# The identity and the matrix of ones begin at another place mod 128 bytes, in a graph network of four layers on eight cores

## The edit

The declarations of ident, ones, bias, neg_half, eps and root_of_one move. ident and ones come behind cols (64 bytes a partition) and bias (16 bytes), and so begin at 96 mod 128 instead of at 0. The tiles between their old place and their new one lie 1,024 bytes lower, and those behind bias's old place, at the end, keep theirs or move by multiples of 128 bytes. No instruction changes but for addresses.

```diff
         late_raw, late_sum = sb("late_raw", [P, LATE, P]), sb("late_sum", [P, L2 + 1, P])
-        ident, ones = sb("ident", [P, P]), sb("ones", [P, P])
         u_raw, w_raw = sb("u_raw", [P, RAW_U, P]), sb("w_raw", [P, RAW_W, P])
         qk_raw = sb("qk_raw", [P, 2, P])
         w_sum = sb("w_sum", [P, 3, P])
 
         cols = sb("cols", [P, 16])
+        bias = sb("bias", [P, 4])
+        ident, ones = sb("ident", [P, P]), sb("ones", [P, P])
+        neg_half = sb("neg_half", [P, C])
+        eps, root_of_one = sb("eps", [P, 1]), sb("root_of_one", [P, 1])
         w_hi, w_lo = sb("w_hi", [P, QK + 1, P], F32R), sb("w_lo", [P, QK + 1, P], F32R)
...
         deg = sb("deg", [P, 7, C])
-        bias = sb("bias", [P, 4])
-        neg_half = sb("neg_half", [P, C])
-        eps, root_of_one = sb("eps", [P, 1]), sb("root_of_one", [P, 1])
         stats, moments = per_unit("stats", [P, HC, 6]), per_unit("moments", [P, HC, 2])
```

## What the kernel has to compute

```python
x = _layernorm(x + gated(x, adj, 5))        # five gated steps: adj @ h, then z, r and the candidate
x = _layernorm(x + chebyshev(x, adj))       # relu of hops over adj, times Theta1
x = _layernorm(x + attention(x, adj))       # exp(8*tanh(QK'/sqrt(128)/8)) * adj, row sums divided out
x = _layernorm(x + laplacian(x, adj))       # two hops over the scaled Laplacian
# one gated step:
m = einsum('nm,bmd->bnd', adj, h); av = concat([m, m])
u3 = h @ u3_w.T + u3_b
z = sigmoid(av @ w3_w.T + w3_b + u3); r = sigmoid(av @ w4_w.T + w4_b + u3)
h = (1 - z) * h + z * tanh(av @ w5_w.T + w5_b + ((r * h) @ u5_w.T + u5_b))
# x is (16, 512, 128) fp32, adj (512, 512) fp32
```

## Where the time went without the edit

| | before |
|---|---|
| time, median of 3 | 137.46 us (137.45 to 138.01) |
| profiled execution: time, span of the slowest core | 138.3 us, 136.6 us |
| spans of the eight cores | 135.0 to 136.6 us |
| mean granted TensorE clock, by core | 0.991 to 1.000 |
| PE busy | 129.3 us, 95% |
| weight loads (PEld) busy | 127.1 us, 93% |
| DVE, ACT, POOL busy | 100.0, 91.9, 51.2 us |

### Profiler output for the unedited kernel

How to read it: one execution, slowest core, us unless ns; L and a number is a source line. 1 busy time by engine, 2 the same in 40 slices (tenths; PEclk the granted TensorE clock), 3 DMA queues, 4 the chain that set the end, 5 groups by cost and what they waited for, 6 DMA issues and landing times.

```text
span 136.6 us, 3062 instructions; the slowest of 8 cores (135.0 to 136.6 us)
## 1 busy us (share of the span) xinstructions
PE 129.3 (95%) x1072; PEld 127.1 (93%) x1072; DVE 100.0 (73%) x337; ACT 91.9 (67%) x242; POOL 51.2 (38%) x69
## 2 busy tenths in 40 slices
PE   6969999999999999999999999999999999999950
PEld 6849999999999999999999999999999999999950
DVE  0349999598998679787999799076795989613682
ACT  3647799797787787889976674534599696645100
POOL 1000002978520458659395434842220253610000
PEclk9999999999999999999999999999999999999997
DMA  4999810000000340000000000000000000000022
GB/s 113 181 261 300 284 38 5 0 5 0 0 0 5 23 54 0 5 0 2 2 0 5 2 0 0 5 0 0 0 7 0 0 0 0 5 0 0 5 77 77
DMA packets 3423, 4.99 MB, mean 37 GB/s; under 512 B 592, under 2 KB 1744, under 8 KB 3408
## 3 DMA queue, kind: packets, MB, share of 16 engines
q1 hardware_dynamic: 3408, 4.79, 13.6%
HBM read 4.26 MB, written 0.53 MB: 35 GB/s over the span
## 4 chain that ended last, share of the span: by engine, by line
PE 86%; DMA 5%; DVE 4%; ACT 1%; SPq 1%; issue 1%; DVEq 0%; ACTq 0%
PE bank L570 10%; PE bank L563 10%; PE bank L564 10%; PE bank L542 7%; PE bank L547 7%; PE bank L543 7%; PE bank L537 6%; DMA At_f<-adjT 5%; PE bank L626 5%; PE bank L742 5%; PE bank L662 3%; PE bank L663 3%; DVE x_nat L1039 2%; PE bank L730 2%; PE bank L731 1%; PE bank L732 1%
## 5 line engine op out<-in xcount | busy, mean ns | idle before, releaser
L1125 POOL TENSOR_TENSOR t_lo<-hT,t_hi 128x256 fp32r<-128x256 f32 x16 | 11.8, 743 | 34.9 <-ACT t_hi L794 34.9
L1129 POOL TENSOR_TENSOR rstd<-rstd,neg_half 128x2 f32<-128x2 f32 x12 | 8.5, 707 | 21.6 <-DVE rstd L1033 21.5
L563 PE MATMUL bank<-adjT_hi,n_hi 128*128 128x256 f32 x64 | 16.4, 282 | 0.0
L564 PE MATMUL bank<-adjT_lo,n_hi 128*128 128x256 f32 x64 | 16.3, 280 | 0.0
L960 DVE TENSOR_TENSOR n_lo<-bank,n_hi 128x256 fp32r<-128x256 f32 x24 | 9.9, 418 | 7.0 <-ACT n_hi L794 6.8
L794 ACT ACTIVATE n_hi<-bank 128x256 fp32r<-128x256 f32 x24 | 9.2, 383 | 5.0 <-PE bank L663 2.8
L570 PE MATMUL bank<-adjT_hi,n_lo 128*128 128x256 f32 x64 | 12.2, 282 | 0.0
L563 PEld LDWEIGHTS bank<-adjT_hi,n_hi 128*128 128x128 f32 x64 | 12.1, 189 | 0.0
L564 PEld LDWEIGHTS bank<-adjT_lo,n_hi 128*128 128x128 f32 x64 | 12.1, 189 | 0.0
L542 PE MATMUL bank<-m_hi,w_hi 128*128 128x256 f32 x40 | 12.0, 303 | 0.0
L960 DVE TENSOR_TENSOR q_lo<-bank,q_hi 128x256 fp32r<-128x256 f32 x24 | 10.1, 420 | 1.9 <-ACT q_hi L794 1.3
(11 more groups left out here) (168 smaller groups left out, 478.3 us busy)
## 6 DMA issues: line engine op xcount, KB each, us to landing
At_f<-adjT SPq DMA_DIRECT2D x4, 256.0 KB, 7.5
A_f<-adj SPq DMA_DIRECT2D x1, 1024.0 KB, 11.4
late_raw<-late_w SPq DMA_DIRECT2D x1, 576.0 KB, 12.2
x_in<-x SPq DMA_DIRECT2D x2, 256.0 KB, 4.4
out<-x_nat SPq DMA_DIRECT2D x4, 128.0 KB, 1.7
w_raw<-w_w SPq DMA_DIRECT2D x1, 256.0 KB, 7.8
dinv_row<-dinv_scratch SPq DMA_DIRECT2D x1, 256.0 KB, 5.1
u_raw<-u_w SPq DMA_DIRECT2D x1, 128.0 KB, 7.6
```

Source lines behind the costliest of these rows:

```text
L563: pe.matmul(b1, n_hi[k][:, c, :], mat_hi[:, c, own], start=start and c == 0, stop=False)
L564: pe.matmul(b1, n_hi[k][:, c, :], mat_lo[:, c, own], start=False, stop=False)
L1125: pool.tensor_tensor(t_lo[k][:, own], hT[u][:], t_hi[k][:, own].bitcast(F32), ALU.subtract)\
```

## Forecast, written ahead of the run

The prediction took TensorE, busy for 95% of the span, as the bound. Its only term, 80 transposes at 0 to 3 ns each, added 0 to 0.24 us, within the earlier spread, so it forecast 137.5 us, range 136.9 to 138.5 us.

## On the chip

The edit cost 0.51% of the run time.

| | before | after |
|---|---|---|
| time, median of 22 runs each, on the same chips | 137.85 us | 138.37 us |
| ratio, with its 95% interval | | 1.0051 (1.0035 to 1.0068) |
| profiled execution: time, span of the slowest core | 138.3 us, 136.6 us | 139.3 us, 137.5 us |
| mean granted TensorE clock, by core | 0.991 to 1.000 | 0.992 to 1.000 |

The medians include executions that a lower granted clock on some cores made longer; the ratio compares only executions without it. The kernel became slower by half a per cent, about 0.7 us (0.0051 x 137.5), and by more than the measurement is uncertain. The forecast of no change was wrong. In a second series on one chip, beside variants, the changed kernel came out at 1.0038 (1.0016 to 1.0060).

The account below looks back on a forecast made before the run.

Parts of the forecast that it names:

- the sum is 80 transposes: Whole kernel: only ident and ones matter, other tiles keep their place mod 128; 80 times one transpose's change, 0 to 0.24 us.
- a transpose costs 0 to 3 ns more with the identity at 96: The 80 identity transposes in TensorE's stream: each about 0.112 us, changing by 0 to 3 ns, 0 to 0.24 us in all.
- The 22 matmuls of the ones at the start: Matmuls of the ones at the kernel's start, while data arrive; named as touched by the change, given no size.
- xv (the values of the attention, an fp32 moving operand): Its 64 matmuls of 130 columns, at mixed places mod 128, take 272 to 277 ns but for one; no quarter stands apart.
- The forecast of the other side: Transposes: 512-byte rows at 96 touch five 128-byte pieces, not four; 2.2 us more, 139.7 us; slower by over 0.5%: chance 0.20.

## Afterwards

### Why the prediction was wrong

The forecast was 137.5 us and no change, with 0.70 for a time within half a per cent. Measured was a slowdown by 0.51% (0.35% to 0.68%), on the edge of that class. That the time itself, 138.37 us, lies within the range given (136.9 to 138.5 us) is luck: nothing in the forecast's working leads to it.

**The main cause.** The slowdown comes from other tiles than the two that the change is about. By declaring ident and ones ahead of them, the change moves the gate weights w (w_hi and w_lo), the states n (n_hi and n_lo) that are the stationary operand of the products with the adjacency matrix, and much that lies behind them, up by 128 bytes in SBUF; their start goes from 192 to 64 mod 256. TensorE runs a stream of fp32r matmuls of 256 columns in one of two rhythms, steps of about 113.3 ns or of about 117.7 ns from start to start, and with w and n at their new place it uses the shorter one far less: of 678 such steps per core, 200 to 210 were short and 384 to 397 long before, 49 short and 551 long after. The changed kernel with its moved tiles 128 bytes higher still, so back at their old place mod 256, took 137.52 us against 137.47 us of the kernel before (ratio 1.0007), with ident and ones still at 96 mod 128. The kernel before with w and n moved by 128 bytes and ident and ones left alone took 137.90 us (1.0030), with 53 short steps; with n alone moved it took 137.55 us beside 137.52 us (0.9997), with 234. So w is needed for the effect; w without n was not run.

**That the change touches ident and ones only, the other tiles keeping their place mod 128, so that the sum is 80 transposes.** This is the step that failed. That they keep it is true of mod 128, and the sum took it to mean that nothing else can change. It left out about 600 matmuls whose stationary operand had moved by 128 bytes. The size left out: some 155 short steps fewer (205 to 49), which at 4.4 ns is an estimate of 0.68 us. All 678 steps sum to 83.43 us before and 83.95 us after, 0.52 us more; other steps of TensorE give back a little, and from the 101st matmul to the last the net is 0.38 us.

**That a transpose costs 0 to 3 ns more with the identity at 96.** Right. The matmul of a transpose kept a median of 272 ns, and the steps that begin at a transpose summed to 5.7 us per core in both kernels (72 of them, a difference of 1 ns each at most). With ident and ones put back to 0 mod 128 and all else as in the changed kernel, the ratio was 1.0047 (1.0024 to 1.0070), and the mean span of the eight cores 135.76 us, against 135.73 us with both at 96. The 22 matmuls of the ones at the start, which the prediction names and gives no term, show no cost either: with the ones alone put back the ratio was 1.0028 (1.0007 to 1.0049), with the identity alone put back 1.0047 (1.0023 to 1.0071).

**That xv (the values of the attention, an fp32 moving operand), with tiles at 64, 96, 0 and 32 mod 128, shows the place mod 128 to be without effect.** The conclusion held, but it was evidence on the wrong question. It is also fp32, in matmuls of 130 columns, and durations were compared where steps were wanted: of the fp32r matmuls, one in the short rhythm shows a median of 276 ns and one in the long 281 ns before and 279 ns after, while steps grew. Durations alone would have pointed the wrong way.

**The forecast of the other side,** a transpose slower by a quarter and 139.7 us, named the wrong place: the time did go up, but not there.

**What stays open.** Two things. The 0.38 us between the 101st matmul and the last are less than the whole: the first 22 executions of each kernel give 0.48 to 0.93 us, twelve more of the changed kernel, on one chip, 0.22 to 0.82 us, and there the mean span of the eight cores, which is steadier than that of the slowest, grew by 0.57 us (0.47 to 0.66). Of the rest, less than 0.1 us can be estimated from the matmuls ahead of the 101st: of 66 more such steps 18 and 30 were short before and 5 after, at 4.4 ns each. A tenth of a microsecond is not placed. And why a stationary tile's place mod 256 should keep TensorE from going over to the short rhythm isn't shown by any trace: the runs show that it does, not by which part of the chip. Nor is the place of w the whole rule: in the last layer's products, whose stationary tile did not move, the change turned 32 steps per core from long to short.

The Trainium skill, "SBUF — State Buffer", section Specifications (TRN2), tells of SBUF lines of 16 bytes, each of which should be hit at least twice. A move by 128 bytes changes nothing in that respect, and so by this rule the time would have stayed as it was. Measured was 1.0030 for a move of w and n by 128 bytes, so what these runs show has another reason.

### What to carry to other kernels

When a declaration moves, list the address of every tile in both programs, not only of the two that were meant, and look at more than one modulus: 128 bytes on the stationary tiles cost 0.3% to 0.5% here, and 256 nothing that shows above the noise. Where TensorE is busy for 95% of the time, compare the steps from start to start of the same matmuls and not their durations. For an effect of half a per cent, the control that undoes only the intended part (here: both tiles back at 0, all else as changed) should be the first run, and it should put back the whole address, not its remainder mod 128.

### What the runs showed of the hardware that was not expected

- A stream of fp32r matmuls of 256 columns, each with its own weight load, at a granted clock of 1.00, has two rhythms, 113.3 and 117.7 ns from start to start. The Trainium skill, "TensorE: Matmul & The Clock Gate", section Back-to-back issue gap, gives N / 2.4 + 2.5 ns for an isolated gap, an estimate of 109.2 ns for 256 columns. Both rhythms here are longer.
- A switch from long to short in the middle of a series mostly shows as one step of 116 ns, or as three steps of about 118, 122 and 118 ns, and then 113 and 114 ns, mostly until the next transpose or fp32 matmul. Over eight cores there were 72 to 97 such switches with w at 192 mod 256 and 2 to 8 with w at 64.
- Right behind the transposes and the fp32 matmuls the rhythm is mostly the long one, and the first step tells which: in the two profiles of the kernel before, of the series of at least seven such matmuls that began with a step of 200 to 204 ns, 382 of 398 ran long over their next five steps and one short; of those that began with 206 or 207 ns, 26 of 30 ran short.
- Moving the states (x_in to recip) by 128 bytes gave the most short steps of all, 282. The ratio of 0.9987 (0.9967 to 1.0008) does not reach beyond the noise, but the mean span of the eight cores does: 134.93 us against 135.14 us, 0.21 us less (0.15 to 0.27).
